# Convolution outputs stored in pairs of channels, read back by two transfers

**Trace summary.** One profiled execution on the slowest core, in us unless ns is written; L12 is line 12 of the kernel. 1 busy time (PEld: TensorE's weight loads), 2 busy tenths in 40 slices (PEclk: granted clock), 3 DMA queues, 4 the chain that ended last, 5 costly groups with the idle time before them and its releaser, 6 DMA issues.

```text
span 4514.5 us, 105038 instructions
## 1 busy us (share of the span) xinstructions
PE 3797.3 (84%) x31008; PEld 2497.5 (55%) x31008; DVE 3282.4 (73%) x5949; ACT 2786.7 (62%) x4521; POOL 1535.9 (34%) x1416
## 2 busy tenths in 40 slices
PE   8789979899797997979979789798897888887962
PEld 5674557545575455744567445673466735566440
DVE  6786679666796767966779567895669955797653
ACT  6677657575575755756657566576656666665730
POOL 1337213371143702436024450335403262133710
PEclk9899999899899998989989999899998999999975
DMA  5369639995499955999459984699747997389939
GB/s 173 117 194 384 239 106 314 326 392 187 126 335 334 371 172 151 333 339 352 155 175 335 346 326 143 209 342 355 288 141 232 343 364 259 121 279 331 383 140 304
DMA packets 736261, 1186.40 MB, mean 263 GB/s; under 512 B 120574, under 2 KB 386223, under 8 KB 735952
## 3 DMA queue, kind: packets, MB, share of 16 engines
q1 hardware_dynamic: 686800, 1144.60, 73.4%
q0 software_dynamic: 49152, 37.87, 3.8%
HBM read 666.27 MB, written 478.15 MB: 253 GB/s over the span
## 4 chain that ended last, share of the span: by engine, by line
issue 27%; PE 26%; DVE 18%; POOL 14%; DMA 5%; SPq 5%; ACT 3%; DVEq 1%; POOLq 0%; ACTq 0%
POOL work L543 13%; PE ps L1331 5%; PE ps L1243 5%; DVE work L930 5%; PE ps L1227 3%; DVE work L935 2%; SPq L392 2%; DVE work L781 2%; DMA work<-conv_out 2%; PE ps L1232 2%; PE ps L1250 2%; PE ps L1386 1%; DVE xr L954 1%; ACT side L605 1%; DMA out<-xr 1%
## 5 line engine op out<-in xcount | busy, mean ns | idle before, releaser
L1331 PE MATMUL ps<-work,arena 128*128 128x384 f16 x3072 | 1047.1, 341 | 119.3 <-DVE work L935 57.3
L508 POOL DMA_DIRECT2D ends<-arena x384 | 209.5, 547 | 2016.5 <-DVE arena L790 1185.0
L1386 PE MATMUL ps<-work,pwh 128*128 128x512 f16 x3072 | 736.4, 384 | 185.1 <-issue 124.4
L1331 PE MATMUL ps<-work,side 128*128 128x224 f16 x3072 | 807.5, 263 | 2.1 <-ACT side L605 0.7
L1331 PE MATMUL ps<-work,ends 128*128 128x192 f16 x3072 | 765.7, 249 | 0.0
L986 DVE SCALAR_TENSOR_TENSOR yst<-ps,xr 128x512 f32<-128x512 f32 x512 | 329.9, 686 | 551.7 <-PE ps L1386 290.4
L930 DVE TENSOR_TENSOR work<-work,k_mask 128x2304 f16<-128x2304 f16 x512 | 691.7, 1351 | 5.1 <-PE ps L1331 1.4
L1386 PEld LDWEIGHTS ps<-work,pwh 128*128 128x128 f16 x3072 | 284.4, 98 | 609.8 <-issue 308.5
L543 POOL TENSOR_TENSOR work<-arena,work 128x1536 f16<-128x1536 f32 x128 | 425.7, 3327 | 551.9 <-ACT work L654 551.8
L1331 PEld LDWEIGHTS ps<-work,arena 128*128 (+1 forms) x3072 | 442.4, 144 | 255.4 <-issue 228.8
L543 POOL TENSOR_TENSOR work<-work 128x1536 f16<-128x1536 f32 x128 | 432.3, 3377 | 170.9 <-ACT work L654 170.9
(11 more groups left out here) (202 smaller groups left out, 6682.5 us busy)
## 6 DMA issues: line engine op xcount, KB each, us to landing
xr<-in_x SPq DMA_DIRECT2D x512, 512.0 KB, 7.5
block_out<-yst SPq DMA_DIRECT2D x256, 512.0 KB, 6.8
xr<-block_out SPq DMA_DIRECT2D x256, 512.0 KB, 6.0
out<-xr SPq DMA_DIRECT2D x256, 512.0 KB, 5.0
conv_out<-work SPq DMA_DIRECT2D x512, 192.0 KB, 4.7
conv_out<-yst SPq DMA_DIRECT2D x512, 192.0 KB, 4.6
work<-conv_out SPq DMA_DIRECT2D x64, 1536.0 KB, 9.8
arena<-conv_out SPq DMA_DIRECT2D x56, 1536.0 KB, 9.6
```

The costliest lines, as they stand in the source:

```text
L1331: return T.matmul(out, lhs, rhs, start=start, stop=stop, skip_group_check=True)
L1386: mm = T.matmul(ps[2 * g + h][:, :], w[:, q, h * P:(h + 1) * P], parts[d][:, 2 - q if g else q], start=(i == 0 and q == 0), stop=(i == 2 a ...
```

**Starting point.**

| | before |
|---|---|
| median time (three runs) | 4520.72 us (4514.58 to 4525.01) |
| the profiled execution's own time | 4516.34 us |
| its span in the trace | 4514.5 us |
| TensorE, VectorE, ScalarE, GpSimd busy | 84%, 73%, 62%, 34% |
| DMA packets, bytes, mean rate | 736261, 1186.40 MB, 263 GB/s |
| stores to `conv_out` | 1,024 of 192 KB |
| loads from `conv_out` | 120 of 1536 KB, 8 of 1344 KB, 8 of 192 KB |

**Computes.**

```python
# layer 0
h = einsum('bchw,oc->bohw', x, pw1_w) + pw1_b          # 256 -> 256 channels
mask = top 128 of the 256 scores from mean(h) -> fc1 -> relu -> fc2
h = relu(h)
offsets = tanh(mean(h) @ off_w.T + off_b).reshape(B, 3, 2)
sel = (h * mask)[:, :128]
for i, base in enumerate([dw3, dw5, dw7]):             # depthwise, 3x3, 5x5, 7x7
    w = base[:128] * (1 + sigmoid(offsets[:, i, 0])) + tanh(offsets[:, i, 1])
    outs.append(depthwise_conv(sel, w))
fused = concatenate(outs)                              # 384 channels
x = einsum('bchw,oc->bohw', fused, pw_w[:, :384]) + pw_b + x
# layer 1
xp = einsum('bchw,mc->bmhw', x, w_in)                  # 256 -> 16 maps
f = fft2(xp); gain from a histogram of |f| over 180 angles
out = x + einsum('bmhw,cm->bchw', real(ifft2(f * gain)), w_out)
```

**Patch.** Two neighbouring channels share one block in DRAM, with the channel's parity inside the place: a partition's run of a pair is 3072 bytes. The staging slots are contiguous by twos, and one store takes a pair when its second channel has been copied. The semaphores of the slots become semaphores of pairs. A load into `gl` is split in two transfers, even channels to even partitions and odd channels to odd ones, each with runs of 1536 bytes; the conversion waits for both.

```diff
+        gst_pair = [work2[:, gst0 + 4 * OUT3 * q:gst0 + 4 * OUT3 * (q + 1)].bitcast(F32) for q in range(2)]
+        gst_pair += [yst2[:, 2 * q * OUT3:2 * (q + 1) * OUT3] for q in range(2)]
...
-        g_dram = nc.dram_tensor("conv_out", [P, NTX, NTY, 2, OUT3 // 2], F32, kind="Internal").ap()
+        g_dram = nc.dram_tensor("conv_out", [P // 2, NTX, NTY, 2, 2, OUT3 // 2], F32, kind="Internal").ap()
...
-                for s in slots:
-                    sp.wait_ge(conv_out, n * P + j * 16 + (4 * g + s + 1 + CR))
-                    sp.dma_start(g_dram[bass.ds(j * 16 + (4 * g + s), 1)].rearrange("c x y h f -> (c x y) (h f)"),
-                                 gst[4 * (g % 2) + s])\
-                        .then_inc(g_out[4 * (g % 2) + s], 16)
+                pair = slots[0] // 2
+                sp.wait_ge(conv_out, n * P + j * 16 + (4 * g + slots[1] + 1 + CR))
+                sp.dma_start(g_dram[bass.ds(j * 8 + (2 * g + pair), 1)].rearrange("c x y b h f -> (c x y) (b h f)"),
+                             gst_pair[2 * (g % 2) + pair]).then_inc(g_out[2 * (g % 2) + pair], 16)
...
-                        sp.dma_start(gl[0][0:EARLY], g_dram[0:EARLY, :, 0, :, :])\
-                            .then_inc(g_early, 16)
+                        for b in range(2):
+                            sp.dma_start(gl[0][b:EARLY:2], g_dram[0:EARLY // 2, :, 0, b, :, :]).then_inc(g_early, 16)
...
-                    sp.dma_start(gl[i], g_dram[:, :, bass.ds(j * 2 + i, 1), :, :].rearrange("c x y h f -> c x (y h) f"))\
-                        .then_inc(g_in[i], 16)
+                    for b in range(2):
+                        sp.dma_start(gl[i][b:P:2], g_dram[:, :, bass.ds(j * 2 + i, 1), b, :, :].rearrange("c x y h f -> c x (y h) f"))\
+                            .then_inc(g_in[i], 16)
...
-                sp.dma_start(gl[0][EARLY:P], g_dram[EARLY:P, :, 0, :, :]).then_inc(g_in[0], 16)
+                for b in range(2):
+                    sp.dma_start(gl[0][EARLY + b:P:2], g_dram[EARLY // 2:P // 2, :, 0, b, :, :]).then_inc(g_in[0], 16)
...
-                        act.wait_ge(g_out[slot], n * GI + jj * 64 + (i * 32 + 16 * (g // 2 + 1)))
+                        act.wait_ge(g_out[slot // 2], n * GI + jj * 64 + (i * 32 + 16 * (g // 2 + 1)))
...
-                    act.wait_ge(g_in[s // 2], n * (16 * J4) + j * 16 + 16)
+                    act.wait_ge(g_in[s // 2], n * (32 * J4) + j * 32 + 32)
```

More of the change, by code:

```diff
@@ L230, in build @@
         conv_ready, conv_out = sem("conv_ready"), sem("conv_out")
-        g_out = [sem(f"g_out{s}") for s in range(GST)]
+        g_out = [sem(f"g_out{q}") for q in range(GST // 2)]
         g_in = [sem(f"g_in{s}") for s in range(2)]
@@ L413, in phase_c @@
                     if g == 1:
-                        for s in range(GST):
+                        for s in range(GST // 2):
                             sp.wait_ge(g_out[s], n * GI + 16 * (EARLY // GST + 1))
                             sp.sem_inc(passed["sp"], 1)
-                        sp.dma_start(gl[0][0:EARLY], g_dram[0:EARLY, :, 0, :, :])\
-                            .then_inc(g_early, 16)
+                        for b in range(2):
+                            sp.dma_start(gl[0][b:EARLY:2], g_dram[0:EARLY // 2, :, 0, b, :, :]).then_inc(g_early, 16)
                 if mix:
@@ L666, in add_bias @@
                                      bias=k["pwb"][:, h:h + 1]).then_inc(xb_done, 1)
-                act.wait_ge(g_early, n * 16 + 16)
+                act.wait_ge(g_early, n * 32 + 32)
                 act.sem_inc(passed["act"], 1)
```

**Forecast.** VectorE was taken to bound the convolution, and the way round one of two load slots the projection. 4520.7 - 7 (fewer stores) + 16 (second load issues) = 4530 us, with 4490 to 4572 us in 8 of 10 cases.

**Effect.** Change in run time: -0.34%.

| | before | after |
|---|---|---|
| median time (five runs each) | 4520.72 us | 4502.05 us |
| range of the runs | 4514.58 to 4525.01 | 4498.08 to 4504.02 |
| time, and span, of the profiled execution | 4516.34, 4514.5 us | 4503.84, 4502.0 us |

The ratio is 0.9966, with a 95% interval of 0.9955 to 0.9977: the change made the kernel faster by about 15 us (0.0034 x 4520.72), at most by 20 and at least by 10; the medians' difference of 18.7 us lies within that. The forecast had been 4530 us.

The account below looks back on a forecast made before the run.

Parts of the forecast that it names:

- Half of the stores lie off the path; 7 us off the end of the convolution: Convolution: 512 fewer stores only shorten the queue left at its end, 1 us in each of seven images, 7 us less.
- the wait at the end: At the convolution's end ScalarE waits 13.5 us for the projection's first load; the shorter queue was to cut this.
- The second issue of each load costs 16 us in the projection: Projection: the second issue adds 0.5 us in each of 64 periods, 32 us if all showed; half taken, 16 us.
- A staging pair comes free one channel later; I count nothing: Convolution: a pair frees only when both channels' store lands; with landings of 4.7 us against eight slots, counted as nothing.
- The strongest way to the other side: longer packets relieve full DMA engines, 4490 us: Convolution and its end: 13.5 us wait shrinks several us per image, second issue hides; about 4490 us; over 0.2% faster: 0.30.

**Why the prediction was wrong.**

The forecast was 4530 us, slower by 9; the kernel came out at 4502.05 us, faster, with a ratio of 0.9966 (0.9955 to 0.9977). The main cause is that SyncE issues one store for two channels instead of two: during the convolution SyncE had been full, and its lateness delayed the end of every image that also mixes. With nothing but the saved issues (runs of 1536 bytes and loads in one transfer, as before) the kernel took 4488.89 us beside 4514.88. With 14 idle increments of a semaphore on SyncE behind each of those stores, and the same transfers, it took 4530.78 us beside 4515.15. The gaps from the convolution's last copy to the projection's first conversion, summed over eight images, were 107.7 us before, 90.8 with the saved issues and 109.7 with the increments.

- **"Half of the stores lie off the path; 7 us off the end of the convolution."** This is the step that failed. I looked at VectorE (busy 106.38 of 107 us) and at the DMA engines (share 1.03) and never at SyncE as an engine with a limit. Its list of waits held the answer: 3.9 us of waiting in 173 us, against 44.4 us after the change. Before, a store was issued 3.06 us after its copy, now 0.59. The stores, the early load of 112 channels and the mixed outputs therefore end sooner, and the load of the last 16 channels, without which the projection can't start, goes out 8.31 us after the last copy instead of 10.15. What it waits for last is the store of a mixed output, which lands 7.48 us after its issue instead of 8.77. The place that I named, the wait at the end, was right; the term was mis-sized: the saved issues are worth 26 us, not 7. The trace of the kernel with nothing else changed places 16.9 us in the gap; for the rest one profile each doesn't show the place. That the gap shrank by 7.1 us in the changed kernel, as if my 7 us had been right, is chance: of the 16.9 us, the split loads took back 7.5 where runs are 1536 bytes long, and 9.8 are taken back in the changed kernel.
- Beside this stands a page of the Trainium skill, "Perfetto Trace Analysis", section "What 'DMA-bound' means": one of its cases is the sequencer that issues, when its track is solid with DMA slices. The trace agrees in part: SyncE waited 3.9 us of 173, but its DMA issues filled only 114 of them, and register and semaphore instructions with the pauses between them nearly all the rest. The Trainium skill recommends large descriptors there; here the measurement differs: fewer issues brought 26 us, and doubling the runs to 3072 bytes brought nothing that could be resolved.
- **"The second issue of each load costs 16 us in the projection."** The cost was real; the size was too large, and the place that the traces show is another. The eight projections took 1174.1 us before and 1173.8 after, and I had charged half of the second issue there. I had also read that no engine is full in the projection, although TensorE is busy 125.12 of its 132 us; its waits for conversions were 6.0 us in 120 of one image before and after, so the second issue delayed none that counts. With the loads split and nothing else changed, the kernel took 4522.59 us beside 4514.88, and the gaps between convolution and projection grew by 8.0 us, 1.0 per image, while the projections grew by 0.6. On top of the saved issues the split costs 11 us, give or take 8 (ratio 0.9966 against 0.9942); there the gaps grew by 7.5 us and the projections by 5.3. "DMA: Bandwidth & Descriptors" of the Trainium skill, section "Rules for kernel authors", advises against two transfers to disjoint partition halves, since both use the same engines. These runs agree with the advice, with nothing gained and 8 to 11 us lost; its reason they don't test.
- **"A staging pair comes free one channel later; I count nothing."** No loss came of it. The 1.2 us of waiting for a slot that I took for an image were those of one image; over the whole execution before, ScalarE's waits for a slot were 44.0 us, and after the change they are gone. No time is shown to hang on them: with only the loads split they were 39.4 us, and the convolutions took 1485.2 us, as in the change (1485.1). That they are gone would fit stores that start 2.5 us sooner, though no run tries it by itself. Where SyncE is full, though, pairs do cost: with the 14 increments ScalarE waited 106.2 us for slots, and the convolutions took 1502.8 us instead of 1488.7.
- **"The strongest way to the other side: longer packets relieve full DMA engines, 4490 us."** The right sign for a wrong reason. The stores' packets were a little cheaper: by the trace's list of packets in the convolution, the median one of 3072 bytes took 121 ns, and one of 1536 bytes 65. But the kernel with the saved issues and the split loads and runs of 1536 bytes took 4499.30 us, at the same ratio of 0.9966 as the full change.

The account is: saved issues, 26 us off; split loads, 11 us on; long packets, nothing that shows; 15 us off in all. It closes by its making, as the 11 us are the difference of two kernels in it; the test of that term is the kernel with only the loads split, which lost 8 to 9 us.

What stays open: some 9 of the 26 us have no place in the traces that stands out of their scatter; long packets could be worth up to some 7 us either way. The projections' sums lie between 1167.1 and 1176.9 us over the eight kernels, one profile each, and these runs don't tell whether the split costs a few microseconds there.

**What to carry to other kernels.**

Where one queue issues everything, read what its engine waits for before costing a change to its transfers: hardly any waiting means that it is full, and then each issue dropped frees time on it, even though no busy share shows that engine. The kernel wins where something on its path, here the load that opens the projection, had been late for it. A layout that makes packets longer may win only by the issues it saves, as here; try the saving alone (one issue with two short runs per partition), which here was 11 us better than the change. Padding an engine with idle instructions measures its slack, and the price of a lost microsecond isn't linear: 0.48 us per pair were almost free (4490.99 us), 0.84 us per pair cost 42 us (4530.78 against 4488.89), part of it by slots that came free late.

**What was not expected of the hardware.**

- A store's issue takes 332 ns at best, but 496 ns on average in the third image's convolution before and 375 ns in the first image's, where nothing is mixed beside it; single ones took up to 2.6 us. A count of issues times the shortest duration understates SyncE's load.
- A store of 64 partitions with runs of 3072 bytes took 513 ns to issue at the median (466 at least), longer than one of 128 partitions with runs of the same length (357) or half of it (379). Halving the partitions didn't halve the issue; it lengthened it. Why is not shown here.
